# Pass 4 of a graph layer: a second PSUM area for one product, a second buffer of signs, and another form of a small add

**Profile.** How to read it: one execution, slowest core, us unless ns; L and a number is a source line. 1 busy time by engine, 2 the same in 40 slices (tenths; PEclk the granted TensorE clock), 3 DMA queues, 4 the chain that set the end, 5 groups by cost and what they waited for, 6 DMA issues and landing times. The chain is left out here.

```text
span 3237.1 us, 66914 instructions
## 1 busy us (share of the span) xinstructions
PE 3049.8 (94%) x16330; PEld 2565.2 (79%) x16330; DVE 2721.3 (84%) x6957; ACT 2305.1 (71%) x4221; POOL 2243.4 (69%) x2580
## 2 busy tenths in 40 slices
PE   7869999999799999999979999999999979999998
PEld 4558888888688888888868888888888867777777
DVE  8979999999587777777758888888888779999997
ACT  0047777777577777777748888888888767777776
POOL 0037677777677787787757777777777667777776
PEclk9979999999899999999989999999999989999999
DMA  1049999999799999999979999999999767777775
GB/s 55 4 170 334 325 332 325 329 332 330 259 275 265 269 273 274 272 267 270 268 198 260 276 279 276 278 279 275 281 278 279 192 246 247 247 252 246 247 247 180
DMA packets 351014, 832.63 MB, mean 257 GB/s; under 512 B 46588, under 2 KB 174653, under 8 KB 350967
## 3 DMA queue, kind: packets, MB, share of 16 engines
q1 hardware_dynamic: 269431, 727.56, 65.2%
q0 software_dynamic: 81536, 104.53, 18.1%
HBM read 468.45 MB, written 363.47 MB: 257 GB/s over the span
## 5 line engine op out<-in xcount | busy, mean ns | idle before, releaser
L1589 POOL TENSOR_TENSOR f_x2b<-f_x,ffnb_row 128x256 f32<-128x256 f32 x392 | 357.4, 941 | 134.5 <-issue 72.1
L1254 POOL DMA_INDIRECT agg_d<-m_comb,m_rowi x196 | 319.4, 1630 | 145.6 <-DMA agg_d<-m_comb,m_rowi 58.2
L609 POOL TENSOR_TENSOR g_roots<-g_ve,minus_half 128x8 f32<-128x8 f32 x98 | 187.3, 1912 | 327.0 <-DVE g_ve L686 327.0
L915 POOL DMA_INDIRECT h_d<-k_comb,k_rowi x196 | 314.8, 1606 | 124.5 <-ACT k_comb L1132 38.7
L1046 PE MATMUL k_pG<-k_xt,k_en 128*128 128x257 f32 x1568 | 362.9, 383 | 22.1 <-ACT k_en L1126 21.1
L1687 PE MATMUL f_pA<-wabsT,f_absx 128*128 128x256 f32 x1568 | 370.1, 379 | 0.0
L1046 PEld LDWEIGHTS k_pG<-k_xt,k_en 128*128 128x128 f32 x1568 | 291.8, 189 | 88.8 <-ACT k_en L1126 33.8
L1687 PEld LDWEIGHTS f_pA<-wabsT,f_absx 128*128 128x128 f32 x1568 | 297.3, 190 | 41.7
L207 PE MATMUL g_pPQ<-wpq_hi,g_xTh 128*128 128x512 f32 x784 | 315.6, 403 | 0.0
L207 PE MATMUL g_pPQ<-wpq_hi,g_xTl 128*128 128x512 f32 x784 | 309.2, 394 | 0.0
L207 PE MATMUL g_pPQ<-wpq_lo,g_xTh 128*128 128x512 f32 x784 | 307.1, 392 | 0.0
(11 more groups left out here) (275 smaller groups left out, 9661.9 us busy)
## 6 DMA issues: line engine op xcount, KB each, us to landing
h_d<-g_h SPq DMA_DIRECT2D x98, 528.0 KB, 4.5
m_h<-h_d SPq DMA_DIRECT2D x98, 528.0 KB, 6.1
g_xt<-in_x SPq DMA_DIRECT2D x98, 512.0 KB, 6.0
xT_d<-g_xTf SPq DMA_DIRECT2D x98, 512.0 KB, 6.6
q_d<-g_qs SPq DMA_DIRECT2D x98, 512.0 KB, 4.5
k_xTf<-xT_d SPq DMA_DIRECT2D x98, 512.0 KB
k_xt<-in_x SPq DMA_DIRECT2D x98, 512.0 KB
agg_d<-k_xb SPq DMA_DIRECT2D x98, 512.0 KB, 5.3
```

The lines of the kernel that those rows point to most:

```text
L609: pool.tensor_tensor(roots[a.u][:, 0:2 * ROWS], ve[a.u][:, :], minus_half[:, :], ALU.pow).then_inc(root_r, 1)
L915: pool.indirect_dma_start(h1_d[:, :], where, comb[a.b][:, c, :], None, compute_op=ALU.add).then_inc(scattered, 16)
L1254: pool.indirect_dma_start(agg2_d[:, :], where, comb[a.b][:, c, :], None, compute_op=ALU.add).then_inc(scattered, 16)
L1589: last = pool.tensor_tensor(x2b[a.b][:, r, :], x2[a.u][:, r, :], ffnb_row[:, :], ALU.add)
```

**Starting point.**

| what | value |
|---|---|
| median of three runs | 3243.08 us (3238.29 to 3243.78) |
| the profiled execution | 3238.8 us, its span 3237.1 us |
| busy over the span | PE 94%, DVE 84%, ACT 71%, POOL 69% |
| busy in the 300 us from 2700 to 3000 us (pass 4) | PE 280.74, DVE 278.39, ACT 226.55, POOL 222.83 us |
| granted TensorE clock there | 1.00 |
| share of the DMA engines there, and what they moved | 0.73, 248 GB/s |
| share of the chain that ended last, whole span | DVE 13%, PE 1%, issue 5% |

**Reference program.**

```python
def _layernorm(x, axis=-1, eps=1e-05):
    m = jnp.mean(x, axis=axis, keepdims=True)
    v = jnp.var(x, axis=axis, keepdims=True)
    return (x - m) / jnp.sqrt(v + eps)
...
    acc = jnp.einsum('mk,nk->mn', jnp.exp(log_x - mx), jnp.exp(log_w - mw))
    log_out = jnp.log(acc) + mx + mw.T
    out_sign = jnp.sign(jnp.einsum('mk,nk->mn', x_sign, w_sign))
    out = out_sign * jnp.exp(log_out) + bias
...
    x = x + _L0_gnn_ref(xn, ...) + _L0_mix_ref(xn[None], ...)[0]
    x = x + _L0_ffn_ref(_layernorm(x, axis=-1)[None], L0_ffn_weight, L0_ffn_bias)[0]
```

**Change tried.** The program holds two PSUM areas for the product of magnitudes and two buffers of output signs, taken in turn by tile number, and PE and ACT wait for the multiplication of the tile before the last one. The constant LN_EPS is added to the four variances of a partition by scalar_tensor_tensor, with a tile of zeros as second tensor operand, where it was tensor_scalar.

```diff
--- before.py
+++ after.py
@@ -157,7 +157,7 @@
         c_parts, e_parts = (sb(n, [P, 2, D], f32r) for n in ("c_parts", "e_parts"))
         bg2c, h_col = sb("bg2c", [P, 2]), sb("h_col", [P, 1])
         ffnb_row = sb("ffnb_row", [P, D])
-        minus_half = sb("minus_half", [P, 2 * ROWS])
+        minus_half, no_more = sb("minus_half", [P, 2 * ROWS]), sb("no_more", [P, ROWS])
         tri, spare, tailmask = sb("tri", [P, 2 * P]), sb("spare", [P, 2]), sb("tailmask", [P, 1])
         gsum = sb("gsum", [P, 2, D + 1])
 
@@ -310,6 +310,7 @@
                 pool.iota(iota_lo[:, :], [[1, COLS]], base=0, channel_multiplier=0, allow_small_or_imprecise_dtypes=True).then_inc(setup_pool, 1)
                 pool.memset(zeros[:, :], 0.0).then_inc(setup_pool, 1)
                 pool.memset(minus_half[:, :], -0.5)
+                pool.memset(no_more[:, :], 0.0)
                 pool.memset(epsb[:, :], FFN_EPS)
                 pool.iota(spare[:, :], [[1, 2]], base=SPARE, channel_multiplier=2, allow_small_or_imprecise_dtypes=True)
                 pool.memset(ident[:, :], 0.0)
@@ -1530,9 +1531,9 @@
         stat, mv = sb4("stat4", [P, ROWS, 6]), ring4("mv4", 4, [P, ROWS, 2])
         ve, rstd, nmr = ring4("ve4", 4, [P, ROWS]), ring4("rstd4", 4, [P, ROWS]), ring4("nmr4", 4, [P, ROWS])
         xf = ring4("xf", 2, [P, ROWS, D])
-        absx, sgnT, osgn = ring4("absx", 2, [P, 2, TILE]), ring4("sgnT", 2, [P, 2, TILE], bf16), sb4("osgn", [P, ROWS, D], bf16)
+        absx, sgnT, osgn = ring4("absx", 2, [P, 2, TILE]), ring4("sgnT", 2, [P, 2, TILE], bf16), ring4("osgn", 2, [P, ROWS, D], bf16)
         prod, x2b, res = ring4("prod", 2, [P, ROWS, D]), ring4("x2b", 2, [P, ROWS, D]), ring4("res", 2, [P, ROWS, D])
-        pX, pS, pA = ps4("pX", [P, 2, TILE]), ps4("pS", [P, 2, TILE]), ps4("pA", [P, 2, TILE])
+        pX, pS, pA = ps4("pX", [P, 2, TILE]), ps4("pS", [P, 2, TILE]), [ps4(f"pA{n}", [P, 2, TILE]) for n in range(2)]
 
         in4, out4 = sems("f_in", 4), sems("f_out", 2)
         x2_r, fstat_steps, fstat_r, froot_r, fnorm_r, xf_r, xf_p, abs_r, sgn_r, sgn_p, ffn_p, osgn_r, prod_r, bias_r, res_r = (sem(n) for n in (
@@ -1625,7 +1626,7 @@
                 ch.link(last)
                 ch.now()
                 ch.end()
-                v.tensor_scalar(ve[a.u][:, :], mv[a.u][:, :, 1], LN_EPS, None, ALU.add).then_inc(fstat_r, 1)
+                v.scalar_tensor_tensor(ve[a.u][:, :], mv[a.u][:, :, 1], LN_EPS, no_more[:, :], ALU.add, ALU.add).then_inc(fstat_r, 1)
 
             def shifts(a):
                 if not a.live():
@@ -1636,7 +1637,7 @@
             def signed(a):
                 dve.wait_ge(ffn_p, a.t + 1)
                 dve.wait_ge(osgn_r, a.t + 1)
-                v.tensor_tensor(prod[a.b][:, :, :], halves(pA), osgn[:, :, :], ALU.mult).then_inc(prod_r, 1)
+                v.tensor_tensor(prod[a.b][:, :, :], halves(pA[a.b]), osgn[a.b][:, :, :], ALU.mult).then_inc(prod_r, 1)
                 dve.wait_ge(prod_r, a.t + 1)
                 dve.wait_ge(bias_r, a.t + 1)
                 after(dve, out4[a.b], 16 * a.uses())
@@ -1679,12 +1680,12 @@
                     for k in range(2):
                         last = te.matmul(halves(pS)[:, r, :], sgnT[a.b][:, k, r * P:(r + 1) * P], wsgnT[:, k, :], start=k == 0, stop=k == 1)
                 last.then_inc(sgn_p, 1)
-                after(pe, prod_r, a.t)
+                after(pe, prod_r, a.t - 1)
                 for half in range(2):
-                    te.matmul(pA[:, half, :], ones[:, :], e_parts[:, :, :].rearrange("p a n -> p (a n)"), start=True, stop=False)
+                    te.matmul(pA[a.b][:, half, :], ones[:, :], e_parts[:, :, :].rearrange("p a n -> p (a n)"), start=True, stop=False)
                     for r in (2 * half, 2 * half + 1):
                         for k in range(2):
-                            last = te.matmul(halves(pA)[:, r, :], absx[a.b][:, k, r * P:(r + 1) * P], wabsT[:, k, :],
+                            last = te.matmul(halves(pA[a.b])[:, r, :], absx[a.b][:, k, r * P:(r + 1) * P], wabsT[:, k, :],
                                              start=False, stop=r % 2 == 1 and k == 1)
                 last.then_inc(ffn_p, 1)
 
@@ -1716,8 +1717,8 @@
                 normalize(a.ahead(2))
                 magnitudes(a.ahead(1))
                 act.wait_ge(sgn_p, a.t + 1)
-                after(act, prod_r, a.t)
-                a_.activation(osgn[:, :, :], halves(pS), ACT.Sign).then_inc(osgn_r, 1)
+                after(act, prod_r, a.t - 1)
+                a_.activation(osgn[a.b][:, :, :], halves(pS), ACT.Sign).then_inc(osgn_r, 1)
 
             normalize(At(0, 0))
             magnitudes(At(0, 0))
```

**Estimate beforehand.** The prediction took VectorE to bound steady pass 4 at 6.30 us a tile. It summed 32 us from the faster add and about 1 us at the pass's end: 3243 - 33 = 3210 us, between 3203 and 3222 us.

**Effect.** New time over old: 1.0025, so close to no change.

The changed kernel took 3250.06 us (median of 11 runs, 3246.53 to 3254.76), the kernel before, timed beside it, 3243.08 us (11 runs). The ratio is 1.0025, 95% interval 1.0017 to 1.0034: slower by 8 us (5.5 to 11 us). The prediction was 3210 us. Ratios and intervals in this document are those on record and not quotients of two medians; here the medians alone differ by 7.0 us, and in the experiments the two figures are up to 0.0012 apart.

A forecast was written before the change was run, and what follows sets the result against it.

The forecast's parts named there:

- VectorE sets the pace of pass 4, and the second area alone brings almost nothing per tile: Steady pass 4: VectorE needs 6.30 us a tile without a gap, so removing PE's 0.41 us idle alone gains almost nothing.
- the 6.30 us of the prediction: Steady pass 4: time per tile, from 184 area-filling matmuls, two per tile, in 580 us.
- About 1 us at the end of the pass: End of pass 4: PE no longer waits for the PSUM area, gaining about 1 us.
- The add of the constant waits for GpSimd inside the instruction: Pass 4's small add: 528 ns against the same-sized shift's 154 ns, read as a wait for GpSimd's bias additions.
- The form with two tensor operands does not have that wait: Pass 4's add in its new form: no wait for GpSimd, saving 0.37 us a tile, 0.34 us after overlap.
- the predicted 32 us: Pass 4's add: 0.34 us saved on each of some 94 steady tiles, 32 us in all.
- the prediction's rival for a slower kernel: Pass 4's add waits a whole GpSimd addition, 0.92 us instead of 0.53 us, 98 times: 3281 us; chance of slower 0.02.
- The gain stays whole down to PE's 5.65 us: Steady pass 4: VectorE's tile falls to 5.96 us, still above PE's 5.65 us, so the 0.34 us gain stays whole.
- the 0.03 us for the overlap of neighbouring VectorE operations: Steady pass 4: some 0.03 us a tile taken off the add's 0.37 us because neighbouring VectorE operations overlap.
- That only pass 4 could change: Whole kernel: unstated assumption; the sum of 33 us counts only pass 4 and nothing for the passes ahead.

**Why the prediction was wrong.**

**The main cause of the slowdown** is the place of the tile of zeros, which stands ahead of the tiles of all passes and moves them by 32 bytes in SBUF, not anything that pass 4 does. The kernel before with an unused tile of 16 bytes in that place, and so the same instructions at addresses 32 bytes further, took 1.0037 times as long, 12 us more; with 80 bytes unused, which moves the tiles by 96 bytes, 1.0049 times, 16 us more. The whole change with its zeros 64 bytes wide, which moves the tiles by 64 bytes, took 0.9997 (0.9988 to 1.0006), and with the zeros behind the tiles of pass 4, so that nothing ahead of it moved, 0.9991 (0.9981 to 1.0000). The change as it was measured took 1.0025. In the profiles pass 2 begins at 852.0 to 853.1 us in the three kernels whose tiles moved by 32 or 96 bytes and at 847.1 to 849.4 us in the five others, and pass 3 takes 6 to 9 us longer in them than the 904.3 us of the kernels whose tiles stayed; moved by 64 bytes it took 4 us longer. The change's 8 us are the loss of some 12 us less the 5 us that pass 4 gained.

**"VectorE sets the pace of pass 4, and the second area alone brings almost nothing per tile"**: right. With the two areas and two sign buffers alone a tile took 6.344 us, before 6.343 us (the 6.30 us of the prediction, from a count in a window, were a little short). PE's idle time moved from the area to the transposes, 38.1 us in 580 us before and 38.9 us in 580 us after, the latter waiting for ScalarE's signs.

**"About 1 us at the end of the pass"**: right in kind, too small. Once the statistics are over, PE is the limit, and with two areas it enters that stretch with a product already finished: 20.3 us from the last add of the constant to the last result instead of 25.3 us. After that add PE has three more products of magnitudes to start instead of four. The areas and buffers alone measured 0.9983, 5.5 us.

**"The add of the constant waits for GpSimd inside the instruction"**: right. The old form took 0.17 us in the first tiles of the pass, where GpSimd was idle, and 0.53 us beside its additions. In the kernel before with the new form and its zeros in PSUM, the add took 0.16 us beside the same running additions, and the kernel 0.9919 of its time, 26 us less.

**"The form with two tensor operands does not have that wait"**: this step failed, and with it the predicted 32 us. With both tensors in SBUF the new form took 516 ns in the mean (528 ns the old one) and ended where GpSimd's additions ended, as the old one did; a tile still took 6.347 us. The evidence taken for it was the shift, the same form in the same size at 154 ns. But the shift runs at a moment when GpSimd is idle: in the timeline of the changed kernel it ends at 2904.50 us and the additions start at 2904.59 us. It had shown only what the form costs alone. The trace of the kernel before held the case that was needed, near the start of pass 4, where the engines have not yet fallen into the order of the steady part. Its lines for GpSimd and DVE:

```profile
2606.61 2.77 POOL L1589 TENSOR_TENSOR f_x2b<-f_x,ffnb_row 128x256 f32<-128x256 f32 x4
...
2606.68 0.68 DVE L1634 SCALAR_TENSOR_TENSOR f_nmr<-f_mv,f_rstd 128x4 f32<-128x4 f32 x1 [0.90 <-POOL f_rstd L1580]
```

Here the same shift begins just behind GpSimd's first addition and takes 0.68 us, one of the four additions (2.77 / 4 = 0.69 us). The Trainium skill, SBUF — State Buffer, section Who interferes with whom, states the rule: a VectorE instruction with two SBUF inputs contends with a GpSimd instruction that reads SBUF, as does one in a 2-port mode, and one with a single SBUF input outside those modes does not. Both cases of the new form agree here: 0.52 us with two tensors in SBUF, 0.16 us with one in SBUF and one in PSUM. The old form, with one tensor, also waited, 0.53 us; the page counts tensor_scalar among the operations that can enter a 2-port mode, and no run here shows the mode.

**"If the new form met the additions near their start it would take a whole one, 0.92 us"**: the prediction's rival for a slower kernel, and its price is too high. The four additions are not alike:

```profile
2901.08 1.22 DVE L1612 TENSOR_TENSOR f_x<-f_zbt,f_a2t 128x1024 f32<-128x1024 f32 x1
2901.27 1.61 POOL L1589 TENSOR_TENSOR f_x2b<-f_x,ffnb_row 128x256 f32<-128x256 f32 x1 [1.39 <-DVE f_res L1643]
```

The first takes 1.61 us, most of it beside DVE's sum, which has two tensors in SBUF and ends at 2902.30 us; the three others share the remaining 2.1 us of the 3.68 us, 0.7 us each. The add starts inside the last one, at 2904.42 us, and ends with it, so what it waits for is the rest of that one addition.

**"The gain stays whole down to PE's 5.65 us"**: with the wait really removed, by zeros in PSUM, a tile took 6.06 us and not 5.96 us, and 26 us were gained where 32 us had been summed for the add. Part of the difference per tile is the 6.30 us it was worked out from, where 6.34 us was right; the gain itself was 0.28 us a tile and not 0.34 us. The term that was too small is the 0.03 us for the overlap of neighbouring VectorE operations: in the kernel before the multiplication began 0.09 us ahead of the long add's end, and behind the short add it began on average 0.01 us after the end, a loss of 0.10 us. Why it starts no earlier, with its inputs ready in the tile that was read, stays open.

**That only pass 4 could change** was not said but assumed in the sum, which puts the passes ahead at nothing. This step failed too, and it is why the kernel became slower: with no tile moved the whole change measured 0.9991. It cost 12 us, more than anything that the change did in the pass it edits.

What stays open is the mechanism of the placement. Passes 1 and 3 keep the DMA engines busy for 0.93 and 0.97 of the time in the windows from 200 to 800 and from 1700 to 2560 us of the kernel before, and pass 4, at 0.73, did not lengthen (637.2, 637.4 and 637.1 us), which speaks for the transfers; pass 2, at 0.93 too, varied too much from one execution to the next to tell. No run separated the transfers' addresses from the engines'. The Trainium skill, DMA: Bandwidth & Descriptors, section How a descriptor splits into AXI transactions, says that a transaction starts from a 256-byte boundary and that bytes fetched below the descriptor's start still cost. By that, 64 bytes of movement should have cost more than 32, as the first tile then starts 128 and not 96 bytes above such a boundary (76416 and 76384); the runs show the opposite, 0.9997 for the change moved by 64 bytes and 1.0025 moved by 32. Whether a multiple of 64 bytes is the true condition also rests on few places: 0, 32, 64 and 96 bytes.

**What to carry to other kernels.**

When a short instruction is stretched by another engine's, compare it only with instructions that run while that engine is busy, and count what each form reads from SBUF: for a two-tensor form, PSUM as the home of one operand removed the meeting here (0.16 us in place of 0.52 us). A new small tile belongs behind the tiles that are transferred to, or in a size that leaves their places as they were, and a change to one pass is judged by the times of all passes. A second buffer behind an engine that doesn't limit moves its idle time and pays only where that engine becomes the limit, here in the last four tiles.

**What the runs showed of the hardware that was not expected.**

- 32 bytes of movement of all tiles, with no instruction changed, made this kernel 0.37% slower (0.23 to 0.50%), and 96 bytes 0.49% (0.35 to 0.63%), with pass 1 ending some 4 us later and pass 3 taking 6 to 9 us longer in the profiles.
- A scalar_tensor_tensor on four numbers per partition took 0.16 us beside GpSimd's additions with one tensor in PSUM, and 0.52 us with both in SBUF.
- The first of GpSimd's four equal additions took 1.61 us beside a VectorE addition of two tensors in SBUF, the others 0.7 us each. That it was held up by it is read from the timeline; no run removed the meeting.
- Pass 2, unchanged, took between 831.4 and 848.9 us over eight profiled executions of eight kernels, while pass 3 agreed within 0.2 us in the four kernels whose tiles had not moved.
